# First attention of a macaron transformer kernel: dequantising planes between the scores of units 1 and 2, and each unit's transposes moved to its end

**Trace summary.** One profiled execution on the slowest core, in us unless ns is written; L12 is line 12 of the kernel. 1 busy time (PEld: TensorE's weight loads), 2 busy tenths in 40 slices (PEclk: granted clock), 3 DMA queues, 4 the chain that ended last, 5 costly groups with the idle time before them and its releaser, 6 DMA issues. The chain is left out here.

```text
span 2746.7 us, 41862 instructions
## 1 busy us (share of the span) xinstructions
PE 2393.5 (87%) x13578; PEld 1983.2 (72%) x13578; DVE 1565.5 (57%) x3012; ACT 1203.4 (44%) x2494; POOL 856.4 (31%) x959
## 2 busy tenths in 40 slices
PE   5599348988898887899499999999999999997998
PEld 3466136766667665688389888888889898987786
DVE  5666856656666665531355656666566566665421
ACT  1345135656555653321255454545445454543311
POOL 0022045335443441000444343525253535321000
PEclk8699669999999998899699999999999999999999
DMA  4021010011101100400100101010101010000300
GB/s 149 19 80 62 19 63 35 24 50 50 46 15 53 46 15 31 127 0 1 64 13 3 40 8 40 9 40 8 40 9 39 10 39 10 9 9 24 104 1 31
DMA packets 64030, 98.51 MB, mean 36 GB/s; under 512 B 6778, under 2 KB 35194, under 8 KB 62330
## 3 DMA queue, kind: packets, MB, share of 16 engines
q1 hardware_dynamic: 54074, 78.50, 8.7%
q10 hardware_dynamic: 9792, 17.83, 2.0%
HBM read 84.51 MB, written 15.99 MB: 37 GB/s over the span
## 5 line engine op out<-in xcount | busy, mean ns | idle before, releaser
L1803 POOL TENSOR_SCALAR a_prob<-a_prob,a_rec 128x768 f32<-128x768 f32 x256 | 233.6, 913 | 570.2 <-DVE a_rec L2080 570.1
L1971 ACT ACTIVATE a_ph<-psum 128x768 fp32r<-128x768 f32 x256 | 208.1, 813 | 434.3 <-PE psum L1848 434.3
L2085 DVE TENSOR_TENSOR a_pl<-psum,a_ph 128x768 fp32r<-128x768 f32 x256 | 245.0, 957 | 113.9 <-ACT a_ph L1971 113.8
L2074 DVE TENSOR_REDUCE a_nmax<-psum 128x1 f32<-128x768 f32 x256 | 244.3, 955 | 54.0 <-PE psum L87 52.9
L87 PE MATMUL psum<-a_ph,a_vh 128*128 128x256 f32 x768 | 236.6, 308 | 14.7 <-DVE a_ol L2091 13.3
L1964 ACT ACTIVATE a_prob<-psum,a_nmax 128x768 f32<-128x768 f32 x256 | 230.2, 899 | 23.5 <-DVE a_nmax L2074 22.3
L87 PE MATMUL psum<-a_ph,a_vl 128*128 128x256 f32 x768 | 216.4, 282 | 0.0
L1848 PE MATMUL psum<-ident,a_prob 128*128 128x128 f32 x1536 | 211.4, 274 | 5.8 <-POOL a_prob L1803 3.0
L87 PE MATMUL psum<-a_pl,a_vh 128*128 128x256 f32 x768 | 216.3, 282 | 0.0
L1848 PEld LDWEIGHTS psum<-ident,a_prob 128*128 128x128 f32 x1536 | 179.4, 141 | 22.5 <-POOL a_prob L1803 6.1
L87 PE MATMUL psum<-a_kh,a_qh 128*128 128x384 f32 x512 | 174.4, 341 | 6.5 <-issue 4.3
(11 more groups left out here) (287 smaller groups left out, 6658.8 us busy)
## 6 DMA issues: line engine op xcount, KB each, us to landing
a_raw<-in_group SPq DMA_DIRECT2D x8, 2048.0 KB, 7.8
a_raw<-in_group SPq DMA_DIRECT2D x8, 1536.0 KB, 8.2
g_wl<-dequantised SPq DMA_DIRECT2D x22, 512.0 KB, 3.5
dq_v<-in_nf ACTq DMA_DIRECT2D x35, 256.0 KB, 2.7
dequantised<-dq_turned ACTq DMA_DIRECT2D x33, 256.0 KB, 2.1
a_raw_o<-in_wo SPq DMA_DIRECT2D x16, 512.0 KB, 3.6
ix_raw<-in_idx_wq SPq DMA_DIRECT2D x16, 256.0 KB, 2.7
g_wl<-dequantised SPq DMA_DIRECT2D x44, 48.0 KB, 2.3
```

The source lines that it names most:

```text
L1803: nc.gpsimd.tensor_scalar(prob[:, v % 2, :], prob[:, v % 2, :], rec[:, v % 2:v % 2 + 1], 1.0, ALU.mult, ALU.mult).then_inc(normed, 1)
L1971: nc.scalar.activation(key_tiles(ph[:, (v // 2) % 2, :, (v % 2) * P:(v % 2 + 1) * P]), turned_banks, ACT.Copy).then_inc(pt_hi, 1)
L2074: nc.vector.tensor_reduce(nmax[:, s:s + 1], c.psum[:, 2 * s:2 * s + 2, 0:HK], mybir.AxisListType.XY, ALU.max, negate=True).then_inc(maxed, 1)
L2085: nc.vector.tensor_tensor(key_tiles(pl[:, m, :, cols]), turned_banks, f32(key_tiles(ph[:, m, :, cols])), ALU.subtract).then_inc(pt_lo, 1)
```

**Timings so far.**

- time, median of 3 runs: 2748.03 us (2747.15 to 2748.65)
- profiled execution, its own time: 2748.46 us
- its span: 2746.7 us
- busy: TensorE (PE) / VectorE (DVE) / ScalarE (ACT) / GpSimd (POOL): 87% / 57% / 44% / 31%
- mean granted TensorE clock over the span: 0.941
- one group of the first attention that carries planes (621.8 to 710.5 us): 88.7 us, PE busy 79.25, granted clock 0.96

**Task.**

```python
q = (rmsnorm(x @ q_a_w) @ q_b_w)                      # 32 heads, 128 + 64 (rope)
kv = rmsnorm(ckv[..., :64]) @ kv_b_w                  # keys and values of 32 heads from one latent
scores = (q_nope @ k_nope.T + q_pe @ k_pe.T) * QKD ** (-0.5)
scores = jnp.where(topk_mask & causal, scores, -jnp.inf)
out = softmax(scores) @ v
x = x + out.reshape(b, s, H * VD) @ o_w
...
# NF4 weights of the later feed-forward, per block of 64:
normalized = flat / absmax
dq = NF4_CODE[searchsorted(bounds, normalized)] * absmax
```

**Modification.** In the groups that carry planes, the 45 planes of a group are dealt out anew. The 15 planes of the first part now end one query product earlier; its scaling, transposes, copy and store stand ahead of the unit loop (the transposes before the scores of unit 0). Six planes of the second part (`fill_planes`) come after the scores of units 0 and 1, and the other 24 are dealt to units 0 to 6 in threes and fours. The second and third parts are finished in units 3 and 7 (before: 4 and 7). In all groups the order within a unit changes: on TensorE the unit's transposes (`turn`) come last, behind the value product of the unit before and the planes; on ScalarE the copies of the transposed weights come behind the exponentials of unit u + 2 and the planes; on VectorE their low part comes behind the maxima of u + 2 and the planes. ScalarE still makes 25 and VectorE 20 of the 45 planes.

```diff
--- before.py
+++ after.py
@@ -1144,12 +1144,13 @@
         absorb_bank = slot(1)
         EARLY = 3
         pe_rows = slice(64, 128)
-        LAST_SEVENTH = 4 * Dequant.STEPS - 18
-        on_act = lambda k: k < 14 or (k >= 15 and (k - 15) % 5 in (0, 2) and k != LAST_SEVENTH)
+        on_act = lambda k: k < 14 or (k % 2 == 1 if 15 <= k < 21 else k >= 21 and k % 3 == 0)
         beside = Beside(c.dequant, NF_BESIDE, on_act, 20 * Dequant.PARTS, (7, 7, 7))
 
-        product_planes = lambda k: range(2 * k, min(2 * k + 2, 15))
-        unit_planes = lambda u: range(15 + 5 * u, 20 + 5 * u) if u < 6 else ()
+        product_planes = lambda k: (range(0, 3) if k == 0 else range(2 * k + 1, 2 * k + 3)) if k < 7 else ()
+        fill_planes = range(15, 21)
+        edges = (21, 24, 27, 30, 34, 38, 42, 45)
+        unit_planes = lambda u: range(edges[u], edges[u + 1]) if u < 7 else ()
         place = lambda u: (u % B, u // B)
 
         def groups(eng, f):
@@ -1206,7 +1207,7 @@
                     for u in range(NU):
                         if u + 1 < NU:
                             normalise(u + 1)
-                        if u == 2 and not first:
+                        if u == 0 and not first:
                             beside.pool_scale(pool, g - 1, 2)
                     if not first:
                         beside.pool_scale(pool, g, 0)
@@ -1318,21 +1319,23 @@
                         last = pe.matmul(c.bank(4 + h // 2)[rows, :], kv[:, h, :], ow[:, h, :], start=True, stop=True)
                     last.then_inc(absorbed, 1)
 
+                    if not first:
+                        beside.tensor_turn(pe, g - 1, 0)
                     scores(g, 0)
                     scores(g, 1)
+                    if not first:
+                        beside.tensor_planes(pe, g - 1, fill_planes)
                     pe.wait_ge(wo_lo, g + 1)
                     for u in range(NU):
                         if u + 2 < NU:
                             scores(g, u + 2)
-                        if u in (1, 4) and not first:
-                            beside.tensor_turn(pe, g - 1, u // 4)
-                        turn(g, u)
-                        if u == 7 and not first:
-                            beside.tensor_turn(pe, g - 1, 2)
+                        if u in (3, 7) and not first:
+                            beside.tensor_turn(pe, g - 1, (u + 1) // 4)
                         if u:
                             weigh(g, u - 1)
                         if not first:
-                            beside.tensor_planes(pe, g - 1, unit_planes(u - 1) if u else product_planes(NQ - 1))
+                            beside.tensor_planes(pe, g - 1, unit_planes(u))
+                        turn(g, u)
                     weigh(g, NU - 1)
 
                 groups(pe, group)
@@ -1372,7 +1375,7 @@
                         if not first:
                             if k == 0:
                                 beside.load(act, g - 1, 2)
-                            beside.scalar_planes(act, g - 1, product_planes(k))
+                            beside.scalar_planes(act, g - 1, product_planes(k) if k < 7 else fill_planes[:2])
                     q_high(NQ - 1)
                     act.wait_ge(absorbed, g * 2 + 3)
                     act.wait_ge(projected, g * TT + 1)
@@ -1398,30 +1401,34 @@
                             act.wait_ge(projected, g * TT + 1)
                         nc.scalar.activation(oh[:, pr, b * S:(b + 1) * S], PO[:, 0:S], ACT.Copy).then_inc(o_hi, 1)
 
+                    if not first:
+                        beside.scalar_copy(act, g - 1, 0)
+                        beside.scalar_planes(act, g - 1, fill_planes[2:])
+                        beside.store(act, g - 1, 0)
                     exps(0)
+                    if not first:
+                        beside.scalar_planes(act, g - 1, unit_planes(0))
                     exps(1)
                     for u in range(NU):
                         n = g * NU + u
                         if u >= 2:
                             o_high(u - 2)
-                        if u in (1, 4) and not first:
-                            beside.scalar_copy(act, g - 1, u // 4)
+                        if u in (3, 7) and not first:
+                            beside.scalar_copy(act, g - 1, (u + 1) // 4)
+                        if u + 2 < NU:
+                            exps(u + 2)
+                        if not first:
+                            if u == 3:
+                                beside.store(act, g - 1, 1)
+                            beside.scalar_planes(act, g - 1, unit_planes(u + 1))
+                            if u in (0, 3):
+                                beside.load(act, g - 1, u // 3)
                         act.wait_ge(turned, n + 3)
                         act.wait_ge(pv_done, n + 1)
                         nc.scalar.activation(p0h[:, u % 2, :, :].rearrange("p h s -> p (h s)"), PT0, ACT.Copy
                                              ).then_inc(pt_hi, 1)
                         nc.scalar.activation(p1[:, u % 2, :, :].rearrange("p h s -> p (h s)"), PT1[:, 0:2 * P], ACT.Copy
                                              ).then_inc(pt_hi, 1)
-                        if u + 2 < NU:
-                            exps(u + 2)
-                        if not first:
-                            if u in (1, 4):
-                                beside.store(act, g - 1, u // 4)
-                            beside.scalar_planes(act, g - 1, unit_planes(u))
-                            if u in (0, 3):
-                                beside.load(act, g - 1, u // 3)
-                            if u == 7:
-                                beside.scalar_copy(act, g - 1, 2)
                     o_high(NU - 2)
                     o_high(NU - 1)
                     if not first:
@@ -1485,7 +1492,11 @@
                         if not first:
                             beside.vector_planes(dve, g - 1, product_planes(k))
 
+                    if not first:
+                        beside.vector_scale(dve, g - 1, 0)
                     q_low(NQ - 1)
+                    if not first:
+                        beside.vector_planes(dve, g - 1, fill_planes)
                     dve.wait_ge(wo_hi, g + 1)
                     nc.vector.tensor_tensor(wol[:, :, :].rearrange("p a n -> p (a n)"), c.banks(4, 2),
                                             f32(woh[:, :, :]).rearrange("p a n -> p (a n)"), ALU.subtract).then_inc(wo_lo, 1)
@@ -1514,6 +1525,8 @@
 
                     maxes(0)
                     maxes(1)
+                    if not first:
+                        beside.vector_planes(dve, g - 1, unit_planes(0))
                     recip(0)
                     for u in range(NU):
                         n, s = g * NU + u, u % 2
@@ -1521,22 +1534,22 @@
                             recip(u + 1)
                         if u >= 2:
                             o_low(u - 2)
-                        if u in (1, 4, 7) and not first:
-                            beside.vector_scale(dve, g - 1, u // 3)
+                        if u in (3, 7) and not first:
+                            beside.vector_scale(dve, g - 1, (u + 1) // 4)
                         if u + 2 < NU:
                             maxes(u + 2)
-                        dve.wait_ge(pt_hi, n * 2 + 2)
-                        flat = lambda ap: ap.rearrange("p h s -> p (h s)")
-                        nc.vector.tensor_tensor(flat(p0l[:, s, :, :]), PT0, flat(f32(p0h[:, s, :, :])), ALU.subtract
-                                                ).then_inc(pt_lo, 1)
                         if not first:
-                            beside.vector_planes(dve, g - 1, unit_planes(u))
-                            if u == 1:
+                            beside.vector_planes(dve, g - 1, unit_planes(u + 1))
+                            if u == 0:
                                 beside.prepare(dve, g - 1, 2)
                             if u == 6:
                                 beside.prepare(dve, g, 0)
                         if u == 7:
                             beside.prepare(dve, g, 1)
+                        dve.wait_ge(pt_hi, n * 2 + 2)
+                        flat = lambda ap: ap.rearrange("p h s -> p (h s)")
+                        nc.vector.tensor_tensor(flat(p0l[:, s, :, :]), PT0, flat(f32(p0h[:, s, :, :])), ALU.subtract
+                                                ).then_inc(pt_lo, 1)
                     o_low(NU - 2)
                     o_low(NU - 1)
```

**Predicted.** TensorE was taken to set the pace in first attention. A 5.9 us gain against a 7.4 us loss gave +1.5 us in seven groups, with about 6 us in the group without planes +16 us: 2762 us, range 2735 to 2788.

**Outcome.** Run time went up by 8.7%.

| | before | after |
|---|---|---|
| time, median | 2747.72 us | 2985.48 us (2982.11 to 2988.61, 4 runs) |
| ratio, 95% interval | | 1.0865 (1.0848 to 1.0882) |
| profiled execution, its span | 2748.46, 2746.7 us | 2983.55, 2981.7 us |
| granted TensorE clock, mean | 0.941 | 0.912 |
| a group with planes | 88.72 us | 119.48 us (the first: 116.76) |

A forecast was written before the change was run, and what follows sets the result against it.

The forecast's parts named there:

- a ring through VectorE: Units of first attention: copies behind exponentials, these behind maxima after VectorE's last subtraction; 5.35 us against 5.0 of TensorE's work.
- the half-speed stretch: After the scores of units 0 and 1, clock averaging 0.72 of full; expected to go, about 2.7 us gained per group.
- a lower clock: If TensorE's idle 2.3 us ahead of the scores lowers the clock again, the time is nearer 2785 us.
- The gain at the front: Per group with planes: fewer planes and transposes in the units, half-speed stretch and a wait gone, less new delays; net 5.9 us.
- the 2.3 us: Ahead of the scores, TensorE idles about 2.3 us because the first transposes wait for VectorE's correction.
- The wait of 1.05 us: TensorE's wait at 662.84 us in a group before the change; expected to go.
- The group without planes: A unit of 3.7 us meets a ring of 4.7 us; about 6 us lost in this group.
- 1.2, 2.3, 1.6 and 4.2 us: TensorE's idle time in units 1, 3, 6 and 7; less 1.9 us the tail waits now, 7.4 us lost per group.
- 1.5 us a group: Net loss in each of seven groups with planes: loss of 7.4 us against a gain of 5.9 us.
- 16 us: Whole kernel: 1.5 us lost in each of seven groups and about 6 us in the group without planes.

**Why the prediction had the direction right and the size wrong.**

**The main cause.** The change makes TensorE's transposes, ScalarE's exponentials and the value product one serial ring. The exponentials have two buffers, so those of unit u + 2 overwrite those of unit u and must wait until unit u is transposed. The change moves the transposes to the end of TensorE's unit, and on ScalarE it puts the exponentials ahead of the copies of the transposed weights, which the next value product needs. The other step of ScalarE that this product needs, the drain of its one PSUM bank (the product before is read out of it by ScalarE, then VectorE), stood behind the exponentials already. So the ring runs: transposes of u, exponentials of u + 2 (1.60 us), a plane (0.61), copies (0.74), the subtractions of the low parts, value product (1.23), planes (1.30), transposes of u + 1. In a unit at full clock that is 7.78 us, of which TensorE is idle for 2.57; only the next scores run beside it. In a later group, where they ran in part at the lower clock, units 2 to 6 took 9.5 to 11.4 us. Giving the exponentials four buffers, with every order as changed, brought the time from 2985.48 to 2821.05 us: 164 of the 238 us. With two buffers, but copies and drain ahead of the exponentials, it was 2820.80 us. Two different cuts through the same ring give the same time within the spread of their runs (2817 to 2825 and 2811 to 2828 us).

**The rest, 73 us, is the end of a group.** In units 6 and 7 there are no further scores to hide the way from transposes to value product; TensorE waited 2.11, 2.62 and 2.11 us there with the second of these cuts, and with the four buffers the next group's first 12.9 us ran at a clock of 0.74. With the last three units back in the old order on top of the second cut, the kernel took 2747.41 us, no different from before.

**The step that failed: when the exponentials may start.** The prediction followed each unit with the exponentials starting as soon as their maxima were there. It gave them a ring through VectorE (last subtraction, maxima, exponentials, plane, copies, subtraction) of 5.35 us a unit. The listing has a second wait one line below that for the maxima: for `turned`, the count of transposed units. Before the change it cost nothing, since the copies of unit u, which need the same transposes, stood ahead of these exponentials; no row of the old trace shows it, as a wait that is always met leaves no idle time. Moving the transposes and the copies made the exponentials wait for it 4.5 to 6.5 us in five units of a group. The ring that was predicted is real, but second: with four buffers the exponentials wait for their maxima (up to 1.9 us), and TensorE waits 0.31 us in a middle unit.

**The drain was left out too.** The prediction let the value product wait for its weights alone. With the copies alone put back ahead of the exponentials, the time fell only to 2920.61 us: the weights were ready at 504.67 us, and the product waited for the drain until 507.03.

**The clock was left to the range.** The prediction expected the half-speed stretch behind the scores of units 0 and 1 to go, and allowed for a lower clock only in a wait ahead of these scores. It did go there: with the planes dealt anew alone, the 12 us that follow these scores ran at 1.00. But the new waits come in every unit, and the mean clock in a group fell from 0.96 to 0.86: the same 456 matmuls cost 13.2 us more, 43% of the 30.8 us a group lost. That share is read from the traces; no run held the clock fixed.

**The gain at the front, around the scores of units 0 and 1, was oversized.** It was put at 5.9 us a group; the planes dealt anew, alone, made the kernel 13.5 us faster, 1.9 us in each of seven groups. TensorE's idle time was forecast to shrink and only moved: 9.5 us of a group before, 9.1 and 9.0 after in the two groups read. The sum of 5.9 leaves out the 2.3 us that the first part's transposes would wait ahead of the scores, so these were, it seems, to take the place of a wait of about that size. TensorE does wait there before, for planes of ScalarE in the query products:

```profile
640.08 0.39 PE L469 MATMUL psum<-dq_plane_a,dq_limbs 128*128 128x512 f16 x1 [1.82 <-ACT dq_plane_a L375]
...
642.99 0.39 PE L469 MATMUL psum<-dq_plane_a,dq_limbs 128*128 128x512 f16 x1 [0.53 <-ACT dq_plane_a L375]
```

But with the planes dealt anew these two waits stayed (1.49 and 0.56 us), and 1.22 us for a VectorE plane and 1.54 us for the first part's correction came on top: 4.8 us where 2.3 were forecast. The wait of 1.05 us for the scaled part, which was to go, became two of 0.79 and 0.78 us.

**The group without planes** was forecast to lose 6 us and lost 22.2 (72.43 to 94.66 us): its exponentials too have five long waits (17.0 us) with no releaser named.

The order within a unit alone cost 265 us, in one run. That and the 13.5 us don't add up to 238 exactly (252). A middle unit with five planes waits 3.19 us in that run, against 2.57 with three or four in the change; that the planes in the ring make the difference is argued, not tested.

**What held.** TensorE sets the pace and the new order costs more than the front gains. The waits that the prediction found unit by unit are nearly those of the kernel without the wait it missed: it had 1.2, 2.3, 1.6 and 4.2 us in units 1, 3, 6 and 7, and with four buffers these were 1.22, 1.13, 2.17 and 4.73 us. The sums are 9.3 and 9.25 us; the parts differ by up to 1.2, so that they agree so well is in part luck. Even so a group there took 96.4 to 98.2 us, 7.7 to 9.5 more than before, where 1.5 were forecast: the front's gain didn't come, and at a clock of 0.93 the matmuls took 4.3 us more. So the direction didn't hang on the missed wait, but its margin, 1.5 us a group, was between a gain and a loss that were both off. Two slips in the sums are too small to matter: the terms of the predicted ring add up to 5.33 us, and 16 us on 2748 are 2764, not 2762.

ScalarE takes its instructions in the order of its program: the copies of unit 1 started 2.3 us after the transposes they read had ended (513.19 to 515.49 us), behind exponentials and a plane. The Trainium skill says so in "TensorE: Matmul & The Clock Gate", in the section on the array's architecture: ScalarE's and VectorE's queues are strict FIFOs. The trace agrees.

**What to carry to other kernels.**

When a step moves later on its engine, list every wait on that step's semaphore, above all those for a buffer to come free. Here a wait that was always met cost nothing and showed in no row, and the move turned it into waits of 4.5 to 6.5 us. Then follow the ring through each engine's fixed order once round, with everything that the next step on the busiest engine needs (here weights and a drained bank): an engine that is idle half the time can still close it, as ScalarE did, which was busy for 44% of the span before.

If a step's order must change, a further buffer or a shorter way through the other engine can cut the ring: 164 and 165 us of 238 here. Moving one of two steps that are needed did little: 65 us, against 165 with both.

The end of a loop can want its own order, where the work that hid a latency runs out: three units of eight were worth 73 us.

**What the runs showed of the hardware.**

The granted clock fell in the middle of units in which TensorE was mostly busy. In unit 1 of the changed kernel's first group with planes it idled for 2.09 us, went on, and less than 2 us later its matmuls were at the lower of the two levels (1.2 and 2.4 GHz):

```profile
508.15 0.38 PE L87 MATMUL psum<-a_p0h,VH 128*128 128x256 f32 x1 [2.09 <-DVE a_p0l L1551]
...
509.77 0.63 PE L469 MATMUL psum<-dq_plane_a,dq_limbs 128*128 128x512 f16 x1
510.20 0.63 PE L470 MATMUL psum<-dq_plane_a,dq_limbs 128*128 128x512 f16 x1
```

These 512-column matmuls start 0.43 us apart. Twelve of the same kind between the scores of units 1 and 2, 10 us earlier, started 0.217 us apart (497.60 to 500.20 us). "TensorE: Matmul & The Clock Gate" of the Trainium skill, in its part on the clock gate, has 426.7 and 215.7 ns for the two levels at that width; the trace agrees. In unit 2 a wait of 2.57 us was not followed by such a stretch, so the length of one wait doesn't tell alone.

In a group of the changed kernel the profile put most of the exponentials' waits down to "issue" (25.0 us in four), named the transposes in one (4.5 us) and the maxima in two (3.4 us). The semaphore in the code, and the 0.09 us between the transposes' end and the exponentials' start, told what the four were.
